# Two heads per stack tile on 64-row tiles, and PSUM dealt out anew between two kinds of attention scores

**Profiler page.** The page is one execution under the profiler, slowest core; times in us unless marked ns, Lnnn a source line. Parts: engine busy times, 40 slices in busy tenths (PEclk is TensorE's granted clock), DMA queues, the critical chain, the costliest instruction groups (busy, mean ns, idle before and its releaser), DMA issues.

```text
span 379.7 us, 7250 instructions
## 1 busy us (share of the span) xinstructions
PE 330.0 (87%) x2238; PEld 153.1 (40%) x2238; DVE 284.8 (75%) x597; ACT 193.0 (51%) x311; POOL 125.9 (33%) x214
## 2 busy tenths in 40 slices
PE   1771677889999999999999999999999989969693
PEld 1661541342453353354345345335335334525241
DVE  6888849888788788878888878887887143695966
ACT  1231511046667566666666655756666966524330
POOL 7486428263330330131042033024014133060631
PEclk9997665589999999999999999999999999998899
DMA  7024497000210021021011022003000000001101
GB/s 224 20 84 166 129 178 276 0 3 1 45 45 1 7 63 21 3 45 43 0 41 43 1 41 43 1 6 68 12 0 1 1 0 3 0 1 28 29 0 55
DMA packets 20233, 16.41 MB, mean 43 GB/s; under 512 B 1994, under 2 KB 20084, under 8 KB 20212
## 3 DMA queue, kind: packets, MB, share of 16 engines
q1 hardware_dynamic: 20064, 15.75, 16.5%
q10 hardware_dynamic: 148, 0.39, 0.3%
HBM read 8.61 MB, written 7.34 MB: 42 GB/s over the span
## 4 chain that ended last, share of the span: by engine, by line
PE 69%; DVE 22%; issue 4%; DMA 2%; POOL 1%; ACT 1%; DVEq 0%; SPq 0%; POOLq 0%; ACTq 0%
PE ring L399 19%; PE pv L458 19%; PE st L442 14%; PE ring L404 5%; DVE pmax L881 4%; DVE xh L800 4%; PE st L526 3%; DVE pmax L878 2%; PE misc L465 2%; DVE stats L771 1%; PE ring L484 1%; POOL rstd L1042 1%; DMA ks<-parts_dram 1%; DVE rot_b L825 1%; DVE x L1004 1%
## 5 line engine op out<-in xcount | busy, mean ns | idle before, releaser
L686 ACT ACTIVATE prob<-st 128x1024 f32<-128x1024 f32 (+1 forms) x192 | 149.0, 812 | 87.0 <-PE st L442 86.3
L399 PE MATMUL ring<-ks,qs 96*128 96x128 bf16 (+2 forms) x640 | 114.5, 276 | 8.1 <-DVE pmax L875 2.4
L881 DVE TENSOR_REDUCE pmax<-ring 128x1 f32<-128x512 f32 x128 | 82.0, 686 | 19.4 <-PE ring L399 18.5
L1126 POOL TENSOR_SCALAR_AFFINE_SELECT prob<-prob 128x512 f32<-128x512 f32 x64 | 40.6, 635 | 156.7 <-ACT prob L686 156.7
L399 PEld LDWEIGHTS ring<-ks,qs 96*128 96x128 bf16 x640 | 50.5, 101 | 102.7 <-DVE pmax L881 49.2
L442 PE MATMUL st<-qs,ks 128*128 128x512 bf16 (+3 forms) x384 | 91.0, 328 | 0.2
L458 PE MATMUL pv<-prob,vg 128*32 128x512 f32 (+3 forms) x768 | 81.8, 498 | 0.0
L871 DVE TENSOR_REDUCE pmax<-ring 128x4 f32<-128x512 f32 x64 | 43.8, 692 | 15.5 <-PE ring L399 14.1
L875 DVE TENSOR_REDUCE pmax<-ring 128x2 f32<-128x512 f32 x64 | 42.5, 691 | 6.0 <-PE ring L399 6.0
L442 PEld LDWEIGHTS st<-qs,ks 128*128 128x128 bf16 x384 | 32.7, 98 | 19.5 <-ACT prob L686 7.5
L404 PE MATMUL ring<-causal_bf,ident_bf 128*128 128x512 bf16 x64 | 27.0, 422 | 5.1 <-DMA ks<-parts_dram 4.0
(11 more groups left out here) (120 smaller groups left out, 304.5 us busy)
## 6 DMA issues: line engine op xcount, KB each, us to landing
parts_dram<-parts SPq DMA_DIRECT2D x8, 384.0 KB, 5.7
qs<-parts_dram SPq DMA_DIRECT2D x16, 192.0 KB, 3.3
ks<-parts_dram SPq DMA_DIRECT2D x16, 192.0 KB, 3.7
parts_dram<-parts SPq DMA_DIRECT2D x8, 256.0 KB, 3.9
x_sb<-in_L_attn_x SPq DMA_DIRECT2D x4, 256.0 KB, 3.8
parts_dram<-parts SPq DMA_DIRECT2D x8, 128.0 KB, 3.4
out_x<-x SPq DMA_DIRECT2D x4, 256.0 KB, 2.3
wffn<-in_L_ffn_W SPq DMA_DIRECT2D x1, 512.0 KB
```

The source lines that it names most:

```text
L399: return pe.matmul(bank[:, col:col + P * w], q[0:ZROWS, i // CT, 2 * pair + half, P * (i % CT):P * (i % CT) + P], k[0:ZROWS, j // CT, 2 * ...
L686: nc.scalar.activation(prob[k % PRING][:, 2 * pair:2 * pair + 2, off:CHUNK], st[:, b0:b0 + 2, off:CHUNK], ACT.Exp, scale=SCALE).then_inc(p ...
L881: last = nc.vector.tensor_reduce(to(what[0], what[1], 3), bank, AX_X, ALU.max)
L1126: nc.gpsimd.affine_select(out=d, in_=d, compare_op=ALU.is_ge, fill=0.0, base=0, pattern=[[0, GH], [1, P]], channel_multiplier=-1).then_inc ...
```

**Old kernel.**

| | before |
|---|---|
| median of 3 runs | 382.96 us (382.44 to 384.49) |
| profiled execution | 381.44 us |
| its span | 379.7 us |
| TensorE (PE) busy | 330.0 us, 87% |
| VectorE (DVE) busy | 284.8 us, 75% |
| ScalarE (ACT) busy | 193.0 us, 51% |
| GpSimd (POOL) busy | 125.9 us, 33% |
| chain that ended last, by engine | PE 69%, DVE 22%, the rest 9% |

**Reference program.**

```python
q = _apply_rope(q)
k = _apply_rope(k)
scores = jnp.einsum('bhqd,bhkd->bhqk', q, k) / dk ** 0.5
causal = jnp.tril(jnp.ones((S, S), dtype=bool))
scores = jnp.where(causal, scores, -jnp.inf)
attn = jax.nn.softmax(scores, axis=-1)
out = jnp.einsum('bhqk,bhkd->bhqd', attn, v)
```

**Patch.** A stack tile now holds two heads, one in rows 0 to 47 and one in rows 64 to 111; the rows of the subtracted maximum follow each of them, and the zeroed rows are gone. Score matmuls use 48 (maxima) or 51 rows (transposed) of one half, and the two heads of a pair are issued one after the other into different PSUM banks. `st` shrinks from four banks to two and `ring` grows from two to four. A maximum unit is now both heads: two banks, read by one reduction of 1024 columns, 18 units per group in the place of 36 items. An exp covers one head (512 columns at most) in the place of two, and the matmul of a head waits for the exp two heads earlier. Each load of a stack is split into two DMAs. In the front stage the banks that `st` has lost are taken from `ring`.

```diff
-ZROWS = 96
-MROW = ZROWS
+MROW = SROWS
+KROWS = MROW + 3
+HALF = P // 2
...
+def max_units():
+    hi = [("diag", i) for i in (4, 6)] + [("wide", 6, 4), ("wide", 7, 5), ("two", 5, 4, 7, 4)]
+    hi += [("full", i, pr) for i in range(4, 8) for pr in (0, 1)]
+    lo = [("diag", i) for i in (0, 2)] + [("wide", 2, 0), ("wide", 3, 1), ("two", 1, 0, 3, 0)]
...
-SHARE = [(1, 1, 1, 1), (0, 1, 1, 1), (0, 1, 2, 1), (0, 1, 2, 1), (0, 1, 2, 1), (0, 1, 1, 1), (0, 1, 1, 0), (0, 1, 1, 0),
-         (0, 1, 1, 1), (0, 1, 1, 1), (0, 1, 1, 0), (0, 1, 1, 0)]
+SHARE = [(1, 0, 1, 0), (0, 1, 0, 1), (0, 1, 0, 1), (0, 1, 0, 1), (0, 1, 0, 1), (0, 1, 0, 1), (0, 1, 0, 0), (0, 1, 0, 0),
+         (0, 1, 0, 1), (0, 1, 0, 0), (0, 1, 0, 0), (0, 0, 0, 0)]
...
-        st = psum("st", [P, 4, CHUNK])
-        ring = psum("ring", [P, 2, CHUNK])
+        st = psum("st", [P, 2, CHUNK])
+        ring = psum("ring", [P, 4, CHUNK])
...
-        qs = [sb(f"qs{i}", [P, 2, GH, CHUNK], BF16) for i in range(2)]
-        ks = [sb(f"ks{i}", [P, 2, GH, CHUNK], BF16) for i in range(2)]
+        qs = [sb(f"qs{i}", [P, 2, 2, CHUNK], BF16) for i in range(2)]
+        ks = [sb(f"ks{i}", [P, 2, 2, CHUNK], BF16) for i in range(2)]
...
+                    by_half = src.rearrange("(p f) d c t -> f (d c) p t", f=2)
+                    for half in range(2):
+                        sp.dma_start(stack[HALF * half:HALF * half + SROWS, hl, :, :], by_half[half]).then_inc(kq_in[par][hl], 16)
...
+                banks = [ring[:, 2 * (n % 2) + half, :] for half in range(2)]
+
+                def both(col, pair, i, j, w, start=True, stop=True):
+                    for half in range(2):
+                        r = HALF * half
+                        last = pe.matmul(banks[half][:, col:col + P * w], q[r:r + SROWS, i // CT, pair, P * (i % CT):P * (i % CT) + P],
+                                         k[r:r + SROWS, j // CT, pair, P * (j % CT):P * (j % CT + w)], start=start, stop=stop)
+                    return last
...
-                unit = 2 * k + pair
                 if k == 0 and pair == 0:
-                    pe.wait_ge(m_in[par][1], 16 * (a + 1))
+                    pe.wait_ge(m_in[par][1], 32 * (a + 1))
                 if k == 8 and pair == 0:
-                    pe.wait_ge(m_in[par][0], 16 * (a + 1))
-                pe.wait_ge(p_ready, 2 * NS * u + unit + 1)
+                    pe.wait_ge(m_in[par][0], 32 * (a + 1))
                 off = max(0, P * j - CHUNK * c)
                 for half in range(2):
-                    slot = 2 * pair + half
-                    last = pe.matmul(st[:, 2 * (unit % 2) + half, off:CHUNK], ks[par][:, j // CT, slot, P * (j % CT):P * (j % CT) + P],
-                                     qs[par][:, c, slot, off:CHUNK], start=True, stop=True)
-                last.then_inc(st_full, 1)
+                    r = HALF * half
+                    pe.wait_ge(p_ready, GH * NS * u + GH * k + 2 * pair + half + 1)
+                    pe.matmul(st[:, half, off:CHUNK], ks[par][r:r + KROWS, j // CT, pair, P * (j % CT):P * (j % CT) + P],
+                              qs[par][r:r + KROWS, c, pair, off:CHUNK], start=True, stop=True).then_inc(st_full, 1)
...
-                act.wait_ge(st_full, 2 * NS * u + unit + 1)
-                b0 = 2 * (unit % 2)
-                nc.scalar.activation(prob[k % PRING][:, 2 * pair:2 * pair + 2, off:CHUNK], st[:, b0:b0 + 2, off:CHUNK],
-                                     ACT.Exp, scale=SCALE).then_inc(p_ready, 1)
+                for half in range(2):
+                    slot = 2 * pair + half
+                    act.wait_ge(st_full, GH * NS * u + GH * k + slot + 1)
+                    nc.scalar.activation(prob[k % PRING][:, slot, off:CHUNK], st[:, half, off:CHUNK],
+                                         ACT.Exp, scale=SCALE).then_inc(p_ready, 1)
...
+                both = ring[:, 2 * (n % 2):2 * (n % 2) + 2, :]
...
+                    dst = pmax[:, hl, :, what[1], i, 3]
+                    src = both
+                nc.vector.tensor_reduce(dst, src, AX_X, ALU.max).then_inc(s_free, 1)
...
-            def clear(i):
-                nc.gpsimd.memset(as_pairs(qs[i]), 0.0).then_inc(own, 1)
-                link(nc.gpsimd.memset(as_pairs(ks[i]), 0.0))
-                c_step[0] += 1
-                pool.wait_ge(own, c_step[0])
-                link(nc.gpsimd.memset(as_pairs(ks[i])[MROW:P, :], minus_ones))
+            def set_subtracted(i):
+                link(nc.gpsimd.memset(as_pairs(ks[i]), minus_ones))
```

More of the change, by code:

```diff
@@ L31 @@
 SROWS = COMBOS * DK
-ZROWS = 96
-MROW = ZROWS
+MROW = SROWS
+KROWS = MROW + 3
+HALF = P // 2
 VW = 32
 NEG = -1.0e30
[L45 to L52, removed]
+def max_units():
+    hi = [("diag", i) for i in (4, 6)] + [("wide", 6, 4), ("wide", 7, 5), ("two", 5, 4, 7, 4)]
+    hi += [("full", i, pr) for i in range(4, 8) for pr in (0, 1)]
+    lo = [("diag", i) for i in (0, 2)] + [("wide", 2, 0), ("wide", 3, 1), ("two", 1, 0, 3, 0)]
     return hi, lo
-HI, LO = max_items()
-ITEMS = HI + LO
-NI, NHI = len(ITEMS), len(HI)
+HI, LO = max_units()
+UNITS = HI + LO
+NI, NHI = len(UNITS), len(HI)
 STEPS = [(1, j) for j in range(8)] + [(0, j) for j in range(4)]
@@ L164, in adaln_block_kernel @@
         v_tok = sb("v_tok", [P, GROUPS, TILES, GH * DK])
-        qs = [sb(f"qs{i}", [P, 2, GH, CHUNK], BF16) for i in range(2)]
-        ks = [sb(f"ks{i}", [P, 2, GH, CHUNK], BF16) for i in range(2)]
+        qs = [sb(f"qs{i}", [P, 2, 2, CHUNK], BF16) for i in range(2)]
+        ks = [sb(f"ks{i}", [P, 2, 2, CHUNK], BF16) for i in range(2)]
         vg = [sb(f"vg{i}", [P, TILES, GH, VW]) for i in range(2)]
         prob = [sb(f"prob{i}", [P, GH, CHUNK]) for i in range(PRING)]
[L171 to L174, removed]
+        pmax = sb("pmax", [P, 2, 2, 2, CT, 4])
+        rmax = [sb(f"rmax{i}", [P, 2, 2, CT]) for i in range(2)]
+        mres = [sb(f"mres{i}", [P, 2, 2, CT]) for i in range(2)]
+        msp = [sb(f"msp{i}", [P, 2, 3, 2, CT], BF16) for i in range(2)]
         mt = [[sb(f"mt{p}{h}", [GH * 3 * CT, P], BF16) for h in range(2)] for p in range(2)]
@@ L225, in adaln_block_kernel @@
         gates_ready = sem("gates_ready")
-        y_banks = [st[:, i, :] for i in range(4)] + [pv[:], misc[:]]
+        front = [st[:, 0, :], st[:, 1, :], ring[:, 2, :], ring[:, 3, :]]
+        y_banks = front + [pv[:], misc[:]]
         def y_tile(n):
@@ L276, in load_stacks @@
                     src = parts_dram[ten, bass.ds(GH * (2 * a + par), GH), :, :, lo:lo + CHUNK]
-                    sp.dma_start(stack[0:SROWS, hl, :, :], src.rearrange("h d c t -> (d c) h t")).then_inc(kq_in[par][hl], 16)
+                    by_half = src.rearrange("(p f) d c t -> f (d c) p t", f=2)
+                    for half in range(2):
+                        sp.dma_start(stack[HALF * half:HALF * half + SROWS, hl, :, :], by_half[half]).then_inc(kq_in[par][hl], 16)
             def load_maxima(a, par, hl):
                 sp.wait_ge(mt_ready, 2 * (2 * a + par) + (1 if hl else 2))
-                sp.dma_start(qs[par][MROW:MROW + 3, hl, :, :], mt[par][hl][:]).then_inc(m_in[par][hl], 16)
+                rows = GH * 3 * CT // 2
+                for half in range(2):
+                    at = HALF * half + MROW
+                    sp.dma_start(qs[par][at:at + 3, hl, :, :], mt[par][hl][rows * half:rows * half + rows, :]).then_inc(m_in[par][hl], 16)
             for c in range(2):
@@ L300, in group @@
                 if loads:
-                    held_by(sp, x_in[0], 16, (st_full, 2 * NS * u + 16))
+                    held_by(sp, x_in[0], 16, (st_full, GH * NS * u + 8 * GH))
                     load_stacks(a + 1, par, 1)
@@ L305, in group @@
                 if loads:
-                    held_by(sp, x_in[0], 16, (st_full, 2 * NS * (u + 1)))
+                    held_by(sp, x_in[0], 16, (st_full, GH * NS * (u + 1)))
                     load_stacks(a + 1, par, 0)
@@ L356, in projections @@
                         pe.wait_ge(rot_ready, 2 * (c - 2) + t // 2 + 1)
-                    last = pe.matmul(st[:, 2 * (c % 2) + t // 2, 2 * D * (t % 2):2 * D * (t % 2 + 1)], ht[:, P * t:P * t + P],
+                    last = pe.matmul(front[2 * (c % 2) + t // 2][:, 2 * D * (t % 2):2 * D * (t % 2 + 1)], ht[:, P * t:P * t + P],
                                      wqkv[:, 0:2 * D], start=True, stop=True)
@@ L386, in _, with max_unit @@
                     qk_transposes(c)
-            def max_item(a, par, n):
-                kind, half, what = ITEMS[n]
+            def max_unit(a, par, n):
+                kind, *what = UNITS[n]
                 q, k = qs[par], ks[par]
                 if n == 0:
-                    pe.wait_ge(kq_in[par][1], 32 * (a + 1))
-                if n == NHI - 16:
-                    pe.wait_ge(kq_in[par][0], 32 * (a + 1))
+                    pe.wait_ge(kq_in[par][1], 64 * (a + 1))
+                if n == NHI - 8:
+                    pe.wait_ge(kq_in[par][0], 64 * (a + 1))
@@ L405, in max_item @@
```

(74 more changed lines are left out.)

19 lines of the change are left out of this document (9 added, 10 removed).

**Effect.** The edit cost 12.6% of the run time.

The changed kernel takes 431.61 us (median of 10 runs, 430.08 to 440.02), the kernel before 382.59 us (10 runs, 381.97 to 385.16). The ratio is 1.126, with a 95% interval of 1.123 to 1.129; it leaves out three executions of the changed kernel, of 436.8 to 440.0 us, that ran in a slower state.

A forecast was written before the change was run, and what follows sets the result against it. The prediction took TensorE's waits for exps, with only two transposed-score banks, to bound the groups at about 36 us against 31. Seven groups +36, the last +4 and first maxima -3 gave about 420 us, range 390 to 455.

The forecast's parts named there:

- The main cause: Transposed scores in the groups: two banks for four, so each matmul waits in TensorE's program order for the exp two heads back.
- Two heads on 64-row tiles run side by side: Score matmuls on TensorE: both kinds take about half their streaming time.
- VectorE gains some 3 us a group: Maximum reads: 36 of 0.69 us become 18 of about 1.22 us, some 3 us less per group.
- A group's exps go from 19.5 to 23.4 us on ScalarE: Exps: 1029 ns for 1024 columns becomes 596 ns for each 512, so ScalarE has more work per group.
- A full step of 3.3 us: Within a group: about 2.1 us with two exps of work, then 1.2 us while TensorE waits for two more.
- 36 us a group: Middle groups: twelve steps averaging about 3.0 us make 36 us per group against 31.
- the average step: Twelve steps of a group, narrower ones shorter, those with a diagonal unit longer: about 3.0 us on average.
- The likeliest case: Whole kernel: about 420 us; a granted clock falling for part of the time was allowed for only in the range.
- Seven groups +36, the last +4: Kernel total: seven groups add 36 us together, the last group adds 4 us.
- First maxima -3: First maxima phase, ahead of the groups: 3 us shorter.

**Why the prediction was right, and which of its terms were not.**

The forecast was 420 us, 390 to 455, slower with a chance of 0.80; the kernel took 431.6 us, 1.126 times the 382.6 of the kernel before (interval 1.123 to 1.129). The main cause was the one forecast: transposed scores with two PSUM banks and one head per exp make TensorE wait in its program order for exps, with maximum units and a weighted sum behind the wait, and then ScalarE has only two exps to do while TensorE catches up. Put alone into the kernel before, with full-height tiles and its own order of work, two banks with one exp per head gave 421.6 us (1.100, 1.091 to 1.109); with four banks and that order kept, the 64-row tiles gave 373.6 us (0.978, 0.970 to 0.985) with one exp per pair and 376.3 us (0.982, 0.972 to 0.993) with one exp per head. How near the forecast came is in part luck: the groups cost 58.5 us more where 40 were forecast, and the part ahead of them gave back 9.6 where 3 were.

Point by point:

- *Two heads on 64-row tiles run side by side.* Right: a pair of 512-column matmuls shows as one bar of 0.39 us where it was 0.60, and the next matmul starts 0.23 us after the pair where it was 0.43. By the Trainium skill's page "TensorEngine Tiling (Array Packing)", section "PSUM Bottleneck", tiling speeds up the matrix engine and not the reading of its results. The trace agrees: an exp of 512 columns takes 596 ns on either layout.
- *VectorE gains some 3 us a group.* One read was sized rightly (1226 ns for 1024 columns, forecast 1.22), the gain was not. The 288 short reads kept VectorE busy for 189.5 us in the whole kernel, 0.66 us each and not 0.69, as in a row they overlap a little; the 144 long ones take 174.0 us. That is 1.9 us a group. It did not decide: VectorE is busy for 23.3 us of 37.5, before for 24.7 of some 31.
- *A group's exps go from 19.5 to 23.4 us on ScalarE.* Too much at both ends: the exps of a group keep it busy for 18.6 us before and 21.4 after (149.0 and 170.8 us in eight groups), as four of 596 ns in a row take 2.16 us.
- *A full step of 3.3 us.* Right in kind, a little too long: weighted sums follow each other at 3.1 us. From the second head's matmul to the next pair's first exp it took 1.96 us (192.86 to 194.82 us in the timeline), where 2.1 were forecast, although the parts named for it (0.2, 1.07 and 0.42 us) add up to 1.7 only; then ScalarE's next two exps held TensorE for 1.13 us, forecast 1.2. What the forecast did not look at is that full steps were as long before (3.15, 3.58 and 3.09 us): the buffers cost their time in the shorter steps, the shortest of which, between the fifth and the sixth weighted sum of a group, went from 1.87 to 3.05 us.
- *36 us a group.* This is the step that failed in its parts: 37.5 was measured, but of two errors that offset each other. With two useless matmuls put into each of seven steps the clock stayed at its full level in the middle groups of the profiled execution, and a group took 34.1 us, so the average step was put too high, 3.0 for 2.84 us. The likeliest case then left out the clock, which the forecast named only for its range: in every group it fell to 1.2 GHz for some 10 us, and that is the other 3.45 us. The two kernels go alike, 20.36 us over seven steps, until the clock falls, and lose 3.46 us to each other in the four steps after that.
- *Seven groups +36, the last +4.* From the first to the last transposed score it became 58.5 us longer. Five groups in the middle gave 5 x 6.65 = 33 us, the first and the last two the other 25, the last two at a clock of 0.82 and 0.72 on average. The last group alone, from its first weighted sum to its tenth, took 29.35 us where it was 21.00: more than 8 us, not 4.
- *First maxima -3.* Mis-sized: all that lies ahead of the groups became 9.6 us shorter. GpSimd's clearing of the second stacks, three memsets of 1.8 us in the kernel before, is one of 0.95 us. In the timeline of GpSimd before:

```profile
31.39 1.80 POOL L1034 MEMSET qs<- 128x2048 f32 x1
33.13 1.80 POOL L1035 MEMSET ks<- 128x2048 f32 x1
35.05 1.80 POOL L1038 MEMSET ks<- 32x2048 f32 x1
```

and in the changed kernel:

```profile
30.73 0.95 POOL L1037 MEMSET ks<- 128x1024 f32 x1
```

  Behind it GpSimd's further work and the first load of a stack come 4.7 us earlier (the load is issued at 39.83 us instead of 44.49), and VectorE's first read of maxima 5.6 us earlier, at 44.71 us instead of 50.33. With the 64-row tiles alone, which have the same memset and the same loads, it starts at 44.50 us. The stretch from there to the last row maximum, read at 69.24 us (before: 78.85), became 4.0 us shorter.

The ledger of a group, each step a run or a trace: 30.9 us before; 29.8 with the 64-row tiles; 29.9 with one exp per head as well; 34.1 with the two banks, the changed order of work and the reads of 1024 columns, at the full clock; 37.5 with the clock as it fell. So the tiles' gain is lost several times over, and of the 6.65 us that the group became longer about half is the wait for the banks (with what the order adds, less what the tiles save), and half the lower clock. In the kernel before, two banks and one exp per head made a group 5.3 us longer, and the changed order 1.3 more. That kernel, with full-height tiles, comes to the same total, 430.9 us (1.129, 1.120 to 1.137), by another way: its matmuls keep TensorE busier (33.9 of 37.5 us a group for 31.9), and its clock stays at 1.00 in these groups, so that none of what they lose is the clock's.

What stays open: what makes the clock fall. It stayed at 1.00 in the middle groups with two banks on full-height tiles, and with four banks on 64-row tiles in the order of before; with four banks on 64-row tiles in the changed order it was 0.95 in two of five groups. No run has the reads of 1024 columns alone. And on why 64-row tiles with four banks save only 1.1 us of a group, although the score matmuls stream in half the time, there is the trace alone: the three full steps stay as they were (3.10, 3.61 and 3.08 us), and ahead of maximum items TensorE stands idle for VectorE's reads for 11.0 us in five groups, before for 0.6. No run tests whether these reads set the steps.

**What to carry to other kernels.**

The room behind a matmul can be worth more than its speed: here two banks fewer cost 5.3 us a group by themselves, and matmuls that stream in half the time save 1.1. So before PSUM banks go from one user to another, write out in program order what the engine still has to issue between the release of a bank and its next use, and set that against the work that the reader has left in the banks it holds. And where TensorE's work is cut on a kernel in which its clock is at the full level, count what the rest of the stage would cost at half of it; one look at the granted clock by stage shows whether it came to that.

**What the runs showed of the hardware.**

- TensorE's clock fell in every group without any long stand-still: its single waits for an exp are 0.7 us at most, and in two stretches of 3.13 us, the one ahead of the fall and the one in which it came, it was busy for 2.53 and 2.44 us, while one with 2.31 us had passed at the full clock. The Trainium skill's page "TensorE: Matmul & The Clock Gate", section "A second HAM failure mode: psum-queue depth-cycling", tells of a kernel whose engine is idle for short times between groups of matmuls as it cycles through PSUM banks, and whose clock swings between the two levels. The trace agrees: 1.00, then 0.50 for about 10 us, then 1.00, once in each group of 37.5 us. But a kernel with the same wait for two banks on full-height tiles kept 1.00 in its middle groups.
- Useless matmuls made the kernel faster: 14 more in each group but the last, and the group fell from 37.53 to 34.08 us in the execution in which they held the clock; the steps ahead of the fall were as long as without them. They did not in every execution (403.2 to 424.7 us at mean clocks of 0.94 to 0.85).
- One read of 1024 columns across two banks takes VectorE 1226 ns, one of 512 columns 686 ns. As reads in a row overlap, joining two saves less than 2 x 686 - 1226 = 146 ns: VectorE was busy for 189.5 us with 288 short reads and for 174.0 us with 144 long ones, 0.11 us less for each pair.
